# Overfull experts' operations between the splits of expert 0's second half, and VectorE's order around the last group's maximum

## The diff under test

In the drain, the subtraction of the maximum and the low part of a slot are issued after the slot's maximum and sum work in three kinds of slots, not ahead of it. The mask `tri` is made during expert 0's first half. The ranking and the naming of the overfull experts move between the splits of expert 0's second half. The first query projection waits for each half of its input by itself.

```diff
--- before.py
+++ after.py
@@ -1373,13 +1373,14 @@
                                          in1=x_sb[:, m, :], op0=ALU.mult, op1=ALU.add).then_inc(yc_ok, 1)
 
             for k in range(NSLOT, SPREAD):
-                if NSLOT < k < DRAIN:
+                late = k == NSLOT or k % SJ in (V_MR, V_U)
+                if k < DRAIN and not late:
                     weigh(0, k + 1, k + 1)
                 for m in chains_in(k, 1):
                     chain(m, k - CHAIN_AT[m])
                 if k < DRAIN:
                     slot(0, k, k)
-                if k == NSLOT:
+                if k < DRAIN and late:
                     weigh(0, k + 1, k + 1)
                 for m in chains_in(k, 0):
                     chain(m, k - CHAIN_AT[m])
@@ -1416,6 +1417,9 @@
                     choose(ROUTES_AT[n])
                 for m in SHARES_AT.get(n, ()):
                     shares(m)
+                if n == RANKS_AT:
+                    dve.wait_ge(mats_ok, 2)
+                    dve.tensor_scalar(tri[:], trio[:], 0.0, None, ALU.is_gt).then_inc(over_ok, 1)
                 if n == RANKS_AT + 1:
                     routes(0, MT - 1, "a")
             chain(MT - 1, 15)
@@ -1432,9 +1436,7 @@
                 over_done(dve.scalar_tensor_tensor(out=overe[:], in0=scp[:, MT - 1, NE:2 * NE], scalar=float(TK), in1=eidx[:],
                                                    op0=ALU.is_gt, op1=ALU.mult))
             def rank_over():
-                dve.wait_ge(mats_ok, 2)
-                over_done(dve.tensor_scalar(tri[:], trio[:], 0.0, None, ALU.is_gt))
-                after_over("tri")
+                after_over("overe")
                 over_done(dve.scalar_tensor_tensor(out=counted[:], in0=overe[:].unsqueeze(1).broadcast_to((P, NE, NE)),
                                                    scalar=0.0, in1=tri[:], op0=ALU.is_gt, op1=ALU.mult))
                 after_over("counted")
@@ -1453,6 +1455,10 @@
                 split_h(1, f)
                 if f == 1:
                     find_over()
+                elif f == 3:
+                    rank_over()
+                elif f == 5:
+                    name_over()
 
             def take_gates():
                 dve.wait_ge(gates_pe, 1)
@@ -1546,8 +1552,6 @@
                                   ALU.subtract).then_inc(y_lo_ok, 1)
 
             xt_low(0)
-            rank_over()
-            name_over()
             for z in range(NZ):
                 for f in range(FT):
                     split_z(z, f)
@@ -1606,7 +1610,7 @@
                     pe.wait_ge(pro_ql, t - GT + 1)
                 for dt in range(DT):
                     if t == 0:
-                        pe.wait_ge(pro_trc, DT)
+                        pe.wait_ge(pro_trc, dt + 1)
                     ins = pe.matmul(q_bank(t), wq_sb[:, dt, t * P:(t + 1) * P], xnT[:, dt, :],
                                     start=dt == 0, stop=dt == DT - 1)
                 ins.then_inc(pro_q, 1)
@@ -2059,7 +2063,7 @@
                 "x2 stats2 aggr2 eps2 ln2 lnT_lo logit top diff index topf oh0 oh1 cnt 1+e w0 w1 gw0 sel gw tw2")
 ROUTE_NO = number("pos_a both_a sum_a slot_a pos_b both_b sum_b slot_b")
 PAIR_NO = number("others step moved_w move kept place0 place1 weight0 weight1 index")
-OVER_NO = number("overe tri counted overi pick0 pick1 pick2 unitf unit")
+OVER_NO = number("tri overe counted overi pick0 pick1 pick2 unitf unit")
 
 
 # ---- launch ----
```

## The program it belongs to

```python
def _L0_xattn_ref(x, context, ...):       # 16 heads of 64
    q = (layernorm(x) @ w_q); k, v = split(context @ w_kv)
    attn = softmax(einsum('bqhd,bkhd->bhqk', q * SCALE, k))
    return (attn @ v @ w_out + b_out) * tanh(gate)
def _L0_attn_ref(x, ...):                 # 8 heads, softmax over q's features and k's rows
    ...
def _L0_ffn_ref(x, W_router, b_router, W1, b1, W2, b2):
    top_vals, top_idx = top_k(x @ W_router + b_router, 2)
    w = softmax(logits kept at top_idx, -inf elsewhere)
    for e in range(8):
        final += (relu(x @ W1[e] + b1[e]) @ W2[e] + b2[e]) * w[:, e]
x = x + xattn(layernorm(x), ctx); x = x + attn(layernorm(x)); x = x + ffn(layernorm(x))
```

## Baseline

| | |
|---|---|
| median of 3 runs | 929.99 us (921.87 to 930.99) |
| the profiled execution | 927.24 us, span 925.5 us |
| PE busy | 894.2 us (97%) |
| DVE (VectorE) busy | 685.6 us (74%) |
| ACT (ScalarE) busy | 542.8 us (59%) |
| POOL (GpSimd) busy | 594.2 us (64%) |

### One profiled run, no edit

One profiled execution on the slowest core, in us unless ns is written; L12 is line 12 of the kernel. 1 busy time (PEld: TensorE's weight loads), 2 busy tenths in 40 slices (PEclk: granted clock), 3 DMA queues, 4 the chain that ended last, 5 costly groups with the idle time before them and its releaser, 6 DMA issues. The chain is left out here.

```text
span 925.5 us, 17222 instructions
## 1 busy us (share of the span) xinstructions
PE 894.2 (97%) x6258; PEld 782.7 (85%) x6258; DVE 685.6 (74%) x1170; ACT 542.8 (59%) x979; POOL 594.2 (64%) x647
## 2 busy tenths in 40 slices
PE   8999999999999999999999999999889998799998
PEld 5568989898898988989898898988778677698997
DVE  6659787877978787797787879676666676867666
ACT  3647666576665766666575665657463442466663
POOL 5649578947957886795796689471000507587775
PEclk9999999999999999999999999999999999899999
DMA  5962223312322331232222122110201422366642
GB/s 166 337 222 70 60 79 81 94 52 79 92 60 80 90 89 51 78 94 63 79 76 61 47 55 67 47 38 1 69 1 62 133 80 69 107 223 228 211 143 80
DMA packets 102803, 88.24 MB, mean 95 GB/s; under 512 B 10032, under 2 KB 98112, under 8 KB 102720
## 3 DMA queue, kind: packets, MB, share of 16 engines
q1 hardware_dynamic: 101952, 85.04, 30.7%
q0 software_dynamic: 768, 2.10, 0.7%
HBM read 67.46 MB, written 19.66 MB: 94 GB/s over the span
## 5 line engine op out<-in xcount | busy, mean ns | idle before, releaser
L1676 PE MATMUL scp<-cn,pt_hi 128*128 128x258 f32 (+1 forms) x832 | 238.9, 287 | 1.5 <-ACT u_sb L900 1.5
L1677 PE MATMUL scp<-cn,pt_hi 128*128 128x256 f32 (+1 forms) x832 | 234.9, 282 | 0.0
L1678 PE MATMUL scp<-cn,pt_lo 128*128 128x258 f32 (+1 forms) x832 | 234.8, 282 | 0.0
L884 ACT ACTIVATE st<-sps 128x512 f32<-128x512 f32 (+1 forms) x208 | 123.6, 594 | 160.1 <-PE sps L1658 160.1
L1166 DVE TENSOR_TENSOR pt_lo<-st,pt_hi 128x512 fp32r<-128x512 f32 (+1 forms) x208 | 199.4, 959 | 14.9 <-ACT pt_hi L893 14.3
L1141 DVE TENSOR_TENSOR st<-st,mbc 128x512 f32<-128x512 f32 (+1 forms) x208 | 161.9, 779 | 40.0 <-ACT mbc L914 39.4
L1658 PE MATMUL sps<-qk_hi,ct_hi 128*128 128x512 f32 (+1 forms) x416 | 168.0, 404 | 3.5 <-DVE cmax L1152 2.6
L1676 PEld LDWEIGHTS scp<-cn,pt_hi 128*128 128x128 f32 (+1 forms) x832 | 156.9, 189 | 10.4 <-DVE pt_lo L1166 2.6
L1658 PE MATMUL sps<-qk_hi,ct_lo 128*128 128x512 f32 (+1 forms) x416 | 164.2, 395 | 0.0
L1677 PEld LDWEIGHTS scp<-cn,pt_hi 128*128 128x128 f32 (+1 forms) x832 | 157.2, 189 | 7.5 <-issue 0.2
L744 POOL TENSOR_TENSOR cn<-raw,zero 128x256 fp32r<-128x256 f32 (+1 forms) x104 | 83.7, 805 | 124.3 <-PE scp L1678 116.0
(11 more groups left out here) (305 smaller groups left out, 1481.6 us busy)
## 6 DMA issues: line engine op xcount, KB each, us to landing
w_raw<-W SPq DMA_DIRECT2D x22, 1024.0 KB, 7.6
raw<-ctx_t SPq DMA_DIRECT2D x96, 128.0 KB, 2.2
raw<-ctx_n SPq DMA_DIRECT2D x96, 128.0 KB, 2.1
raw<-qk_scratch SPq DMA_DIRECT2D x56, 128.0 KB, 2.0
xg_scratch<-zrow SPq DMA_DIRECT2D x32, 128.0 KB, 2.3
yg_scratch<-zrow SPq DMA_DIRECT2D x32, 128.0 KB, 2.3
qk_scratch<-stage_b SPq DMA_DIRECT2D x4, 896.0 KB, 6.3
qk_scratch<-stage_a SPq DMA_DIRECT2D x4, 896.0 KB, 6.8
```

The lines of the kernel that those rows point to most:

```text
L884: act.activation(st[0:rows(j), par, j, :], sps[0:rows(j), u % 2, :], ACT.Copy).then_inc(out_ok, 1)
L1676: pe.matmul(scp[:, t, 0:D + 2], hi, cn[0:rows(j), j, 0:D + 2], start=j == 0, stop=False)
L1677: pe.matmul(scp[:, t, 0:D], hi, cn[0:rows(j), j, D + 2:CNW], start=False, stop=False)
L1678: ins = pe.matmul(scp[:, t, 0:D + 2], lo, cn[0:rows(j), j, 0:D + 2], start=False, stop=j == SJ - 1)
```

## Expected

The prediction took TensorE, 97% busy, to bound the kernel. Gains of 5.4 + 1.2 + 0.4 = 7.0 us off 929.99 gave 923.0 us, between 916 and 932.

## Timing with the edit

Faster: a run takes 0.96% less time than it did.

The changed kernel takes 920.5 us (median of 14 executions, 917.68 to 921.52), against 930.0 us before (median of 14 on the same chips, 921.87 to 931.23). The ratio is 0.9904, with a 95% interval of 0.9889 to 0.992: 0.8 to 1.1% less time. The profiled execution took 918.12 us with a span of 916.4 us, 9.1 us under the span of before.

A forecast was written before the change was run, and what follows sets the result against it.

The forecast's parts named there:

- The experts' part: First gathered expert's first-layer tile: moving mask, count and naming removes 6.90 us idle plus 1.5 us, less 3 us: 5.4 us.
- 1.5 us of low clock: Matmuls behind the 6.90 us idle time run slow, twelve taking 2.24 us against 1.41 us later; about 1.5 us gained.
- 3 us for the naming: Naming near 782.3 us, inside GpSimd's stretch: three operations each wait one or two GpSimd operations; 3 us cost, estimated.
- a gap just before GpSimd's run: Count starts about 778.7 us in VectorE's idle 1.98 us, most likely takes under 1 us and costs nothing.
- strongest way to a slower kernel: Count misses its gap, GpSimd holds VectorE until 790.1 us; with a second hold on naming, about 934 us.
- The drain's new order: Last group's maximum: one subtraction and one low part go behind it, returning up to 1.2 of TensorE's 1.83 us idle.
- The projection: First query projection starts after half of its input, returning up to 0.4 us.

## Review

### Why the prediction was right, and where its reasons were not

The forecast of 923.0 us, within 916 to 932, came out at 920.5 us; a change of under 1% was called likeliest and 0.96% was measured, with an interval of 0.8 to 1.1% that takes in either side of 1%. The forecast gain of 7.0 us was 2.5 us short of the measured 9.5 us.

The main cause of the measured gain, 5.6 of the 9.1 us between the two profiles, is that VectorE's mask and count no longer stand ahead of the first gathered unit's splits. There they can be held for up to 8.6 us, until GpSimd's run of weight operations ends: three of five profiles show it, and the clusters of times say that it happens in most executions. TensorE's idle time there fell from 6.90 to 0.42 us. Moving this group alone brought the median from 929.89 to 924.23 us. Making GpSimd idle at that place cut the mask from 3.40 to 0.18 us and the count from 5.25 to 0.23 us, and ending GpSimd's run 4.6 us sooner took 4.9 us off the median with nothing of the change in the kernel. The second cause is VectorE's new order in the drain, with the projection: 3.5 us between the profiles. Timed alone it brought the median from 929.89 to 924.44 us, about as much as the first, and the intervals do not rank the two; that the experts' part is the larger rests on the traces.

Point by point:

- The experts' part was priced at 5.4 us: 6.90 us of idle time and 1.5 us of low clock behind it, less 3 us for the naming. The traces give 5.6 us, and that the two agree is in part luck: behind the transposes of the first unit's rows 7.7 us were won, not 8.4, and ahead of them 2.1 us were lost, not 3. Of these 2.1 us the naming cost TensorE 1.4; the other 0.7 were lost before the count began. The naming occupied VectorE for 2.1 us, 1.54 us of it in three operations that take 0.32 us with GpSimd idle.
- The naming's price can be higher than in that profile, and the prediction had no term for it. In the changed kernel TensorE idled 2.39 us ahead of the transposes of the first unit's rows and its granted clock stayed at 1.00. In the two other profiles with the naming in the new place (the experts' part alone; the mask put beside the count) it idled 3.05 and 2.92 us, the clock fell to 0.57 and 0.64 over 4 us, and TensorE needed 8.8 and 8.7 us from these transposes to a later tile of the first unit that it reached in 7.4 us in the changed kernel. The profiled execution of the changed kernel (918.12 us) is one of its five shortest (917.68 to 918.87 us). Over the whole execution the mean granted clock was 0.998 to 1.00 in those five and 0.996 to 0.998 in the nine longer ones; no profile shows where it fell in these.
- One reason was wrong, and the count came out well by luck. The prediction had the count start in a gap just before GpSimd's run. In the changed kernel it started 0.40 us after the run had begun, and was still done in 0.45 us; with the experts' part alone it did start in the gap, by 0.26 us, and took 0.43 us. The prediction's strongest way to a slower kernel was that an operation issued beside GpSimd's run waits until that run ends. This is true of the old place (3 of 5 profiles with both engines at work there show it), and there the run lasted until 794.68 us, not 790.1 us. In the new place none of three profiles shows it, and the 31 times of the three kernels with the moved operations lie within 4 us of each other for each kernel, with no cluster 6 to 8 us above the rest. What makes the new place safe is not settled. The mask, made there too in the midst of the run, took 0.27 us.
- The drain's new order was priced by the last group's maximum alone, at 1.2 us, and this is the term that was most wrong in size. The traces give 2.4 us. The reduction of the column came 1.2 us sooner, as said (TensorE's idle time fell from 1.83 to 0.62 us). The other 1.2 us come from the second kind of slot that the diff reorders and that the prediction did not price: the reciprocal of the row sums now stands ahead of a subtraction and a low part, and TensorE's wait for the scaled output fell from 1.53 to 0.32 us.
- With the new order a fall of the clock was not seen again. In five of six profiles with the old order the granted clock averaged 0.91 over 20 us about the 1.83 us of idle time, and the step behind it came 0.8 to 1.5 us later; in all four with the new order it stayed at 1.00. The profiled execution of before had been spared this, which would help to explain why it took 927.24 us and the median 930.0 us. The prediction read its terms from that one execution and took them off a median.
- The projection brought 0.66 us, not 0.4 us: its first matmul no longer waits for the second half of its input. A further 0.5 us of lead arises in the attention groups, where profiles of the old and the new order overlap; whether it belongs to the change is open.
- The order and the projection alone brought the median from 929.89 to 924.44 us. The two parts add up to 11.1 us by the medians and the whole change gives 9.5 us; the intervals (0.9965 and 0.9951 with 0.3% either way) do not tell the two sums apart.

The early mask itself counts for nothing that can be measured: with the mask put beside the count in the new place the kernel took 920.9 us.

The gain is one over executions in which the hold comes. Where it stays away the old place is the better one: with only the count and the naming put back there, the five short executions of twelve took 916.74 to 919.14 us, and in the same set all seven with the mask, the count and the naming in the new place took 919.42 to 922.07 us. What the move buys is that the hold no longer comes.

### What to carry to other kernels

A tiny operation with a long time in one profile can be a collision, as here, and then the cure is another place in the program or of the other engine's run, not a cheaper operation; ask first what the other engine runs there, how long its unbroken run is, and whether one executed instance was typical. Where the times of one kernel fall into two clusters, one profiled execution does not settle a cause: time each variant many times and compare the clusters. When a reorder touches several kinds of slots, price each one.

### What the runs showed of the hardware

- A VectorE operation on 64 elements per partition was held for 8.64 us by GpSimd operations of 0.70 and 2.3 us each, and let go 0.06 us after the last; in other profiles the count in the same place took 0.62 and 1.45 us. Which one happens differs from execution to execution: 5 short and 7 long of 12 with only the count and the naming in that place.
- Beside the same GpSimd operations but 7 to 10 us earlier in the program, between splits that read PSUM, the same VectorE operations took no longer than about one GpSimd operation of 0.70 us each (0.43 to 0.68 us for the count, 1.5 to 2.1 us for three naming operations) in all three profiles. Why is open.
- TensorE's granted clock fell about an idle time of 1.83 us in five profiles of six; with the idle time of 0.62 us that took its place it stayed at 1.00 there in four of four. Behind idle times of 2.92 and 3.05 us it fell too, behind one of 2.39 us it did not.
